# A Mamba-style scan with a ternary FFN on eight cores: softplus and the step size placed later in every step, and two joins reordered

**Trace summary.** The page is one execution under the profiler, slowest core; times in us unless marked ns, Lnnn a source line. Parts: engine busy times, 40 slices in busy tenths (PEclk is TensorE's granted clock), DMA queues, the critical chain, the costliest instruction groups (busy, mean ns, idle before and its releaser), DMA issues.

```text
span 3723.7 us, 58539 instructions; the slowest of 8 cores (3703.6 to 3723.7 us)
## 1 busy us (share of the span) xinstructions
PE 3470.1 (93%) x17412; PEld 2311.1 (62%) x17412; DVE 2771.0 (74%) x3001; ACT 2195.0 (59%) x4174; POOL 1962.8 (53%) x1605
## 2 busy tenths in 40 slices
PE   7999998999989879888779999999999999999998
PEld 6887887888878778777754444444444444444443
DVE  4989989999999999999988777777777433334342
ACT  4988878878788888888876577777761000000000
POOL 4988989989899898999961222222210000000000
PEclk8888788887987999999989999999999999999999
DMA  6868556565655666656678787888879665665651
GB/s 205 243 197 234 181 195 179 179 195 188 198 178 168 202 192 198 191 176 209 203 276 276 240 258 256 261 274 286 285 233 280 170 142 147 166 162 136 162 156 51
DMA packets 339226, 756.49 MB, mean 203 GB/s; under 512 B 187616, under 2 KB 196448, under 8 KB 293600
## 3 DMA queue, kind: packets, MB, share of 16 engines
q1 hardware_dynamic: 314448, 645.52, 57.4%
q0 software_dynamic: 24080, 106.97, 9.5%
q10 hardware_dynamic: 384, 0.26, 0.0%
HBM read 577.28 MB, written 118.75 MB: 187 GB/s over the span
## 4 chain that ended last, share of the span: by engine, by line
PE 60%; DVE 17%; issue 9%; ACT 9%; DMA 3%; POOL 2%; DVEq 0%; ACTq 0%; SPq 0%; POOLq 0%
PE pb L1651 24%; PE pb L1625 21%; PE pb L1531 8%; DVE pb L1150 8%; DVE hcb L1170 5%; ACT pb L771 5%; PE pb L1546 4%; PE pb L1513 2%; POOL ub L1384 2%; DMA wsl<-w2t 1%; DVE hcb L1150 1%; DVE bnst L1079 1%; ACT wsl L698 1%; PE pb L1506 1%; DMA bbf<-bc_s 1%
## 5 line engine op out<-in xcount | busy, mean ns | idle before, releaser
L1384 POOL TENSOR_TENSOR ub<-dxt,bbf 128x1024 f32<-128x1024 f32 x512 | 1206.8, 2389 | 65.5 <-DMA bbf<-bc_s 56.6
L1531 PE MATMUL pb<-xlt,wxt 128*128 128x256 f32 x4096 | 1020.1, 409 | 22.7 <-DVE dtb L1132 21.8
L1531 PEld LDWEIGHTS pb<-xlt,wxt 128*128 128x128 f32 x4096 | 828.9, 206 | 156.0 <-issue 33.9
L771 ACT ACTIVATE pb<-dtb,appT 128x255 f32<-128x255 f32 x2048 | 852.9, 463 | 115.3 <-DVE pb L1150 73.9
L1625 PE MATMUL pb<-w1s,xq1t 128*128 128x512 fp8e4 x4096 | 884.7, 379 | 2.2 <-ACT w1s L1000 2.2
L1651 PE MATMUL pb<-w2s,xq2t 128*128 128x512 fp8e4 x4096 | 884.2, 379 | 0.0
L1150 DVE TENSOR_TENSOR_SCAN pb<-pb,ub 128x1024 f32<-128x1024 f32 x355 | 813.8, 2292 | 54.1 <-ACT pb L771 16.4
L1546 PE MATMUL pb<-identT,hcb 128*128 128x128 f32 x4064 | 592.5, 311 | 179.5 <-DVE hcb L1170 178.8
L1625 PEld LDWEIGHTS pb<-w1s,xq1t 128*128 128x128 bf16 x4096 | 400.8, 98 | 485.0 <-issue 2.7
L1651 PEld LDWEIGHTS pb<-w2s,xq2t 128*128 128x128 bf16 x4096 | 400.8, 98 | 483.3
L1546 PEld LDWEIGHTS pb<-identT,hcb 128*128 128x128 f32 x4064 | 554.4, 162 | 217.4 <-issue 211.2
(11 more groups left out here) (109 smaller groups left out, 2659.9 us busy)
## 6 DMA issues: line engine op xcount, KB each, us to landing
wxt<-wxpt SPq DMA_DIRECT2D x128, 1024.0 KB, 7.1
wsl<-w1t SPq DMA_DIRECT2D x72, 1024.0 KB, 7.5
wsl<-w2t SPq DMA_DIRECT2D x64, 1024.0 KB, 7.6
gp<-w2t SPq DMA_DIRECT2D x128, 512.0 KB, 5.4
g_s<-gb SPq DMA_DIRECT2D x256, 256.0 KB, 4.1
gp<-g_s SPq DMA_DIRECT2D x128, 512.0 KB, 5.1
w1r<-w1t POOLq DMA_DIRECT2D x112, 512.0 KB, 5.9
tok<-x SPq DMA_DIRECT2D x32, 1024.0 KB, 8.7
```

The source lines that it names most:

```text
L771: e.activation(out=a_ps[g % 2][:, n * TC + 1:(n + 1) * TC], in_=dtb[k % 3][:, 1:TC], func=AF.Exp, scale=app[:, dh * NST + s:dh * NST + s + ...
L1384: e.tensor_mul(ub[:, at_:at_ + 4 * TC].rearrange("p (n t) -> p n t", n=4), dxt[k % 2].unsqueeze(1).to_broadcast([128, 4, TC]), bbf[:, j * ...
L1531: mm = e.matmul(x_ps, wxt[k % 2][:, dc * 128:(dc + 1) * 128], xlt[c % 2][:, dc * TC:(dc + 1) * TC], start=(dc == 0), stop=(dc == ND - 1))
```

**Starting point.**

| what | value |
|---|---|
| profiled execution, its own time | 3725.19 us |
| its span (slowest core) | 3723.7 us |
| median of 3 timed runs | 3710.06 us |
| TensorE matmul busy | 3470.1 us (93%) |
| VectorE busy | 2771.0 us (74%) |
| ScalarE busy | 2195.0 us (59%) |
| GpSimd busy | 1962.8 us (53%) |
| granted clock of the eight cores | 0.929 to 0.947 |
| 60 to 500 us: TensorE / VectorE / GpSimd busy | 409.56 / 394.56 / 395.21 us |
| 1000 to 1500 us: the same | 436.19 / 468.19 / 462.93 us |
| 2350 to 2900 us (FFN): the same | 550.00 / 401.94 / 101.96 us |

**Reference program.**

```python
def ref(x, A_log, D, W_xproj, w1, b1, w2, b2):
    u = layernorm(x)
    x_proj = einsum('bld,ed->ble', u, W_xproj)
    dt = softplus(x_proj[..., :2048])
    B, C = x_proj[..., 2048:2064], x_proj[..., 2064:]
    A = -exp(A_log)                     # 2048 channels x 16 states
    # for every token t, a scan along the sequence:
    #   h = exp(dt_t * A) * h + dt_t * B_t * u_t
    #   y_t = sum_n h * C_t + D * u_t
    x = x + layernorm(y)
    # bitlinear: layernorm, tokens rounded to 8 bits, weights to -1, 0, 1
    h = gelu(bitlinear(layernorm(x), w1, b1))      # 8192 wide
    return x + layernorm(bitlinear(h, w2, b2))
```

**Change tried.** In every step from 1 on, the three softplus passes for step `k+2` move from ahead of the decays of group 2 (the third group) to just ahead of those of group 3, behind any weight slice that stands there. VectorE's step size for `k+2` moves from behind the scan of group 1 to behind that of group 2. At the first join, the start of the scan stage, the projection for step 1 goes to the bank `y_ps`, so it needs no free `x_ps`, and that for step 2 waits for the first step size alone. At the second, in the first FFN stage, ScalarE's sign of w1 moves ahead of the weight slice of the same tile.

```diff
+    def x_bank(k):
+        return y_ps if k == 1 else x_ps
+
+    def soft_late(k):
+        return k >= 1
...
-            e.activation(out=sp_, in_=x_ps, func=AF.Abs).then_inc(s_ab, 1)
+            e.activation(out=sp_, in_=x_bank(k), func=AF.Abs).then_inc(s_ab, 1)
...
             if k + 1 < NK:
                 act_a0(e, k + 1)
-            if 1 <= k < NK - 2:
+            if 1 <= k < NK - 2 and not soft_late(k):
                 for step in range(3):
                     act_softplus(e, k + 2, step)
...
             for n in early:
                 act_slice(e, n)
+            if 1 <= k < NK - 2 and soft_late(k):
+                for step in range(3):
+                    act_softplus(e, k + 2, step)
             for n in range(4):
                 act_decay(e, k, 3, n)
...
         for i in range(NTB, NG1):
             act_gelu(e, i)
+            fs, tb = divmod(i, NTB)
+            if 1 <= fs < NFS - 1 and tb % 2 == 0:
+                act_w1(e, (fs - 1) * 8 + tb // 2)
             if i in slice_of:
                 act_slice(e, slice_of[i])
...
-            fs, tb = divmod(i, NTB)
-            if 1 <= fs < NFS - 1 and tb % 2 == 0:
-                act_w1(e, (fs - 1) * 8 + tb // 2)
...
-            e.scalar_tensor_tensor(out=dtb[k % 3], in0=x_ps, scalar=0.0,
+            e.scalar_tensor_tensor(out=dtb[k % 3], in0=x_bank(k), scalar=0.0,
...
-                    if j == (1 if k else 3) and k + 2 < NK:
+                    if j == (2 if k == 0 or soft_late(k) else 1) and k + 2 < NK:
                         step_size(k + 2)
...
-            if k >= 1:
-                e.wait_ge(s_dt, k)
+            if k >= 2:
+                e.wait_ge(s_dt, k if k >= 3 else 1)
...
-            mm = e.matmul(x_ps, wxt[k % 2][:, dc * 128:(dc + 1) * 128],
+            mm = e.matmul(x_bank(k), wxt[k % 2][:, dc * 128:(dc + 1) * 128],
```

**After the run.** Change in run time: +2.6%.

The changed kernel takes 3810.16 us (median of 4 runs), the kernel before 3708.86 us beside it: ratio 1.0259, 95% interval 1.0217 to 1.03. Some executions of each kernel are longer, with a lower granted clock on part of the chip; the ratios leave them out, while a median in us is of all runs unless the text says otherwise. The profiled execution of after has a span of 3803.5 us against 3723.7. The granted clock of its cores is 0.930 to 0.953 and was 0.929 to 0.947, and in the scan stage (60 to 1930 us) of the two slowest cores it is 0.87 and was 0.86, so the loss is not one of clock.

What follows compares the result with a forecast made beforehand. It took VectorE and GpSimd to pace ordinary steps and TensorE to be full in the stretches with transposes. From 3710 us it added 14 lost and took off 5 gained, about 3718 us, between 3682 and 3752.

Steps and rivals of the forecast that it cites:

- the term that carried the loss: Scan stage: TensorE enters each transpose stretch up to 4 us later; net 2 us in seven chunks, 14 us lost.
- 3710 + 14 - 5: Whole kernel: 3710 us plus 14 us lost in the chunks, less 5 us gained at the joins, given as about 3718.
- That the late start is free in an ordinary step: Scan steps without transposes: TensorE's idle time ahead of the y sum (178.8 us) shrinks and moves ahead of the projection, free.
- VectorE's wait for softplus: Full stretch of the scan stage: 41.2 us taken away, most turning up again at the y sum freeing a product buffer.
- That ScalarE may add a little: Scan stage: ScalarE, with a weight slice and softplus ahead of the fourth decays, may add a little time; no size given.
- the relief that the forecast named as the way to a faster kernel: Full stretch: decays no longer stand behind a late projection; half of 41.2 us kept plus the joins' 5 us gives 3685 us.
- The joins: Head: earlier second and third projections gain 3 us together; second join: sign of w1 before weight slice, at most 2 us.

**Why the prediction was wrong.**

The forecast was 3718 us, between 3682 and 3752, with a chance of 0.05 for slower by over 2%; it came out 2.6% slower. Its direction was right; the term that carried the loss was over six times too small. (The terms as they stand, 3710 + 14 - 5, make 3719.)

- **The main cause** is the later start of TensorE's projection of x. The step size behind the third scan frees the projection's only bank one product, one scan and a copy later. A kernel with all orders as before, the joins' aside, whose projection alone waited for that third scan, took 3867.39 us, against 3718.65 us without this wait and 3725.08 us for the kernel before. The changed kernel loses less than that, 2.6%, as its late softplus wins part of it back.
- **The step that failed** is the price of that late start. The forecast counted it once per chunk: TensorE enters the stretch with transposes up to 4 us late and has no gaps in it, and VectorE makes good 1 to 2 us at its end, net 2 us in each of seven chunks, 14 us. But the step size is late in every step of that stretch. TensorE, full there before (20.00 of 20 us), got gaps ahead of its projections, 3.83 us and 1.34 us in two neighbouring steps, and was busy only 15.13 and 17.70 of 20 us. In steps 7 to 15 the chunks lost 89.5 us, about 12 us in each of the seven chunks with transposes in place of 2. With the late places in steps 6 to 15 alone the ratio to before was 1.0308, with them in steps 0 to 5 alone 1.0034 (0.9973 to 1.0095).
- **How one late start feeds the next** was not in the forecast. The token transposes stand inside the projection, and ScalarE evicts them ahead of the next decays. Its wait for them rose from 34.5 to 116.9 us; VectorE's waits rose from 18.9 to 60.5 us for decays and from 12.9 to 31.5 us for the carry; the next step size came late in turn. By the Trainium skill, *PSUM — Partial Sum Buffer*, section "Engine vs sequencer instructions", the queues of ScalarE and VectorE are strict FIFO, so each works in the order of its program; the trace agrees, as decays that needed nothing of the transposes ran only after the eviction (1207.97 us, behind an eviction that had waited 1.01 us). With the transposes moved ahead of the projection the wait fell to 52.0 us and the ratio from 1.0259 to 1.0186. The intervals of the ratios overlap, but steps 7 to 15 became shorter on all eight cores, by 22 of the 87 us that they had lost in the mean, so this link carries part of the loss. The rest was not separated: it may run through the transposes' remaining wait, through softplus, which stood behind a weight slice in one step shown (2.13 us of a gap of 3.83), through the y sum, or through GpSimd, whose wait for ScalarE rose from 24.7 to 126.5 us.
- **That the late start is free in an ordinary step** was right for this kernel, but not for the reason given, that TensorE has time to spare there. Steps 0 to 6 took 817.7 us before and 814.0 after. With the projection alone made late and softplus left early they took 849.6 us in the mean of the cores, 37 us more than without that wait: ScalarE then stood 189.1 us at softplus over the scan stage (63.9 us without that wait), with decays behind it. With softplus late as well nothing was lost there.
- **VectorE's wait for softplus** (41.2 us before) was to be taken away and mostly to turn up again at the y sum that frees a product buffer. It never left its place: it is 48.4 us after, and in one step the trace shows softplus behind a weight slice. A wait of 16.8 us for the y sum came on top.
- **That ScalarE may add a little** had the wrong sign in sum. The late softplus helps a kernel whose projection is late: with softplus back in its early place and the step size left late the time was 3867.0 us, while the full change's ratio of 1.0259 makes 3822 us of the 3725.08 us beside it. With softplus early ScalarE stood 232.3 us waiting for the late projection with decays behind it; with softplus late, 6.6 us (53.8 before the change). That is the relief that the forecast named as the way to a faster kernel; it came, and was outweighed. By this single run it wins back about 45 of the 142 us that the late projection costs. Without a late projection it was not tried.
- **The joins** were forecast to give 5 us; alone they gave 8 (ratio 0.9978, 0.9958 to 0.9997).

A second bank for the projection might break the chain at its start. It wasn't tried: all eight banks are in use, and the free half of the projection's bank can't serve, because TensorE would write it while ScalarE or VectorE read the other half. The Trainium skill, *PSUM — Partial Sum Buffer*, section "PSUM bank collisions raise a hardware error", says that two engines may not be in one bank and quadrant (32 of its partitions) at once, even at different addresses; no run here shows it. Softplus late but ahead of the weight slice was not tried either.

**What to carry to other kernels.**

An instruction that frees a buffer for another engine is part of that engine's schedule: before moving it later, follow the released engine to the fullest stretch and see what stands behind it there. A delay that recurs in every step of a stretch must be priced per step around the whole loop, not once at the entrance. Slack on the released engine alone does not make it free: ask also which engine waits in its own order for what the released one makes, and what stands behind that wait. A wait taken off one engine is no gain until the trace shows what that engine, and the one that it releases, wait for next.

**What was not expected.**

An engine with idle time could not be delayed without loss. A single wait put on TensorE, which had waited 196 us in the scan stage before, cost 149 us, 37 of them in ordinary steps, where TensorE had gaps. And the time was the same whether the step size was moved on VectorE with it (3867.0 us, one run) or left where it was (3867.39 us).
